# Layer-norm statistics of a two-layer cross-attention: split sums and two fp32r matmuls in place of one fp32 matmul

## What was changed

After the addition GpSimd writes a rounded fp32r copy of the sum and the rest (sum minus copy), and only the rest raises the semaphore that TensorE waits for. TensorE multiplies both with an fp32r matrix of ones into the same accumulator. That matrix is now set by VectorE's memset and is not loaded. Four buffers and three semaphores are added; the scratch for dynamic DMA is set to 1024.

```diff
-        ones = sb("ones", [P, P])
+        ones = sb("ones", [P, P], F32R)
+        zs_hi, zs_lo = sb("zs_hi", [P, TOK], F32R), sb("zs_lo", [P, TOK], F32R)
+        qs_hi, qs_lo = sb("qs_hi", [P, TOK], F32R), sb("qs_lo", [P, TOK], F32R)
...
-            load("ones", ones[:], const("ones"))
...
-            def statistic(out, src, done):
+            def statistic(out, hi, lo, done):
-                pe.matmul(out, ones[:], src, start=True, stop=True).then_inc(done, 1)
+                pe.matmul(out, ones[:], hi, start=True, stop=False)
+                pe.matmul(out, ones[:], lo, start=False, stop=True).then_inc(done, 1)
...
-                    statistic(psF[:, 0, :], sqsum[:], var_ready[0])
+                    statistic(psF[:, 0, :], qs_hi[:], qs_lo[:], var_ready[0])
...
-                    statistic(psF[:, 1, :], zsum[:], mean_ready)
+                    statistic(psF[:, 1, :], zs_hi[:], zs_lo[:], mean_ready)
...
+            dve.memset(f(ones[:]), 1.0 / D).then_inc(ones_set, 1)
...
+            def split_sum(src, total, hi, lo, step, n, done):
+                pool.tensor_tensor(total[:], src[:, 0, :], src[:, 1, :], ALU.add).then_inc(step, 1)
+                wait_alone(pool, gpsimd_passed, (step, n + 1))
+                rounded(hi[:], total[:]).then_inc(step, 1)
+                pool.wait_ge(step, n + 2)
+                pool.tensor_tensor(lo[:], total[:], f(hi[:]), ALU.subtract).then_inc(done, 1)
...
             def residual_sum(t):
                 wait(pool, z1_ready, t.count(KC, KC))
-                pool.tensor_tensor(zsum[:], att[:, 0, :], att[:, 1, :], ALU.add).then_inc(zsum_ready, 1)
+                split_sum(att, zsum, zs_hi, zs_lo, zs_step, t.count(4, 0), zsum_ready)
...
-    nc = bacc.Bacc("TRN2", target_bir_lowering=False, num_devices=1)
+    nc = bacc.Bacc("TRN2", target_bir_lowering=False, num_devices=1, dynamic_dma_scratch_size=1024)
```

More of the change, by code:

```diff
@@ L67 @@
 for _n, _w in (("ident", P), ("center", KC * D), ("select", PAIRS * P), ("tile", HC * KEYS),
-               ("ones", P), ("head", HC), ("spot", KC * HC), ("half", 2 * DH), ("causal", KEYS)):
+               ("head", HC), ("spot", KC * HC), ("half", 2 * DH), ("causal", KEYS)):
     CCOL[_n] = (at, _w)
@@ L96, in constants @@
     part("tile")[MROW:] = np.tile(np.eye(KEYS), (1, HC))
-    part("ones")[:] = 1.0 / D
     part("head")[:] = r[:, None] // DH == np.arange(HC)[None]
@@ L242, in build @@
         set_up = sem("set_up")
+        ones_set = sem("ones_set")
+        zs_step, sq_step = sem("zs_step"), sem("sq_step")
         consts_ready = sem("consts_ready")
@@ L638, in drain_step @@
                     wait(pe, sqsum_ready[1], tv.count(1, 1))
-                    statistic(psF[:, 1, :], zsum[:], var_ready[1])
+                    statistic(psF[:, 1, :], zs_hi[:], zs_lo[:], var_ready[1])
                     for i in range(SUB):
@@ L747, in _ @@
             pe.wait_ge(loaded["ident"], 16)
-            pe.wait_ge(loaded["ones"], 16)
+            pe.wait_ge(ones_set, 1)
             run_steps(pe, step)
@@ L1217, in _ @@
             blocks(1, Tile(0, 0))
+            def split_sum(src, total, hi, lo, step, n, done):
[4 more added lines that the diff above has]
+                pool.tensor_tensor(lo[:], total[:], f(hi[:]), ALU.subtract).then_inc(done, 1)
             def residual_sum(t):
                 wait(pool, z1_ready, t.count(KC, KC))
-                pool.tensor_tensor(zsum[:], att[:, 0, :], att[:, 1, :], ALU.add).then_inc(zsum_ready, 1)
+                split_sum(att, zsum, zs_hi, zs_lo, zs_step, t.count(4, 0), zsum_ready)
             def square_sum(t, src):
                 wait(pool, sq_ready[1], t.count(1, 1))
-                pool.tensor_tensor(zsum[:], src[:, 0, :], src[:, 1, :], ALU.add).then_inc(sqsum_ready[1], 1)
+                split_sum(src, zsum, zs_hi, zs_lo, zs_step, t.count(4, 2), sqsum_ready[1])
             def step(tn, tx, ty, tv, to):
@@ L1244, in step @@
                     wait(pool, sq_ready[0], tx.count(1, 1))
-                    pool.tensor_tensor(sqsum[:], sq[:, 0, :], sq[:, 1, :], ALU.add).then_inc(sqsum_ready[0], 1)
+                    split_sum(sq, sqsum, qs_hi, qs_lo, sq_step, tx.count(2, 0), sqsum_ready[0])
                 if tv is not None:
```

## What the kernel has to compute

```python
# layer 0
o = softmax(mask(q @ k.T * 0.25)) @ v @ Wo.T + bo
x = x + o
mu = mean(x, -1); var = mean((x - mu)**2, -1)
x = (x - mu) / sqrt(var + 1e-5) * gamma + beta
# layer 1, with a causal mask
a = softmax(causal(Q @ K.T / 4)) @ V + x
a = (a - mean(a)) * rsqrt(var(a) + 1e-5) * g + b
out = gelu(a @ W1.T + b1) @ W2.T + b2 + a
```

## The kernel as it stood

| | before |
|---|---|
| median of 3 runs | 616.28 us |
| profiled execution, its span | 617.25 us, 615.3 us |
| TensorE busy | 575.1 us (93%) |
| VectorE busy | 404.0 us (66%) |
| ScalarE busy | 303.6 us (49%) |
| GpSimd busy | 220.5 us (36%), 184 instructions |
| chain that ended last | PE 82%, DVE 12%, ACT 2% |
| mean granted TensorE clock | 0.975 of full speed |

### Its profile

The page is one execution under the profiler, slowest core; times in us unless marked ns, Lnnn a source line. Parts: engine busy times, 40 slices in busy tenths (PEclk is TensorE's granted clock), DMA queues, the critical chain, the costliest instruction groups (busy, mean ns, idle before and its releaser), DMA issues.

```text
span 615.3 us, 7205 instructions
## 1 busy us (share of the span) xinstructions
PE 575.1 (93%) x2608; PEld 381.7 (62%) x2608; DVE 404.0 (66%) x375; ACT 303.6 (49%) x447; POOL 220.5 (36%) x184
## 2 busy tenths in 40 slices
PE   2998996978999999999999999999999999889997
PEld 1656753634765767676766677676757576545776
DVE  0527588288936976398838883797649873869230
ACT  1225441335665266627572566536662667236661
POOL 3442202140263516820461636600653353101843
PEclk9998799878999999999999999999999999999999
DMA  8500100000001000100000000100000000000000
GB/s 269 175 1 1 36 1 8 28 3 0 1 0 38 18 18 2 36 19 19 0 34 3 34 0 0 36 17 17 0 0 17 19 2 0 0 19 16 2 34 35
DMA packets 11916, 14.71 MB, mean 24 GB/s; under 512 B 3569, under 2 KB 7153, under 8 KB 11890
## 3 DMA queue, kind: packets, MB, share of 16 engines
q1 hardware_dynamic: 9632, 13.83, 6.6%
q10 hardware_dynamic: 2258, 0.54, 0.4%
HBM read 10.17 MB, written 4.19 MB: 23 GB/s over the span
## 4 chain that ended last, share of the span: by engine, by line
PE 82%; DVE 12%; ACT 2%; DMA 1%; issue 1%; POOL 0%; ACTq 0%; DVEq 0%
PE psP L390 7%; PE psP L392 7%; PE psP L391 7%; PE psS L524 6%; PE psA L390 5%; PE psA L391 5%; PE psA L392 5%; PE psS L495 4%; DVE rden L1032 3%; PE psF L592 3%; DVE mx L1022 3%; PE psS L531 3%; PE psF L546 2%; PE psP L546 2%; PE psS L526 2%; PE psS L527 2%
## 5 line engine op out<-in xcount | busy, mean ns | idle before, releaser
L1236 POOL TENSOR_TENSOR h_lo<-h_f,h_hi 128x512 fp32r<-128x512 f32 x64 | 88.7, 1388 | 182.1 <-ACT h_hi L814 180.5
L832 ACT ACTIVATE probs<-psS 128x512 f32<-128x512 f32 x128 | 76.6, 598 | 62.6 <-PE psS L531 24.6
L1032 DVE RECIPROCAL rden<-psP 128x512 f32<-128x512 f32 x16 | 53.7, 3355 | 74.6 <-PE psP L549 74.4
L1022 DVE TENSOR_REDUCE mx<-psS 128x8 f32<-128x512 f32 x128 | 82.0, 682 | 14.2 <-PE psS L497 7.5
L1032 DVE RECIPROCAL rden<-psF 128x512 f32<-128x512 f32 x16 | 53.7, 3358 | 22.6 <-PE psF L549 22.5
L812 ACT ACTIVATE h_f<-psP,b1f 128x512 f32<-128x512 f32 x64 | 44.0, 688 | 45.1 <-PE psP L392 41.9
L495 PE MATMUL psS<-kb_hi,q_hi 128*128 128x512 f32 x128 | 57.2, 473 | 6.6 <-DVE mx L1022 5.2
L524 PE MATMUL psS<-q_lo,kb_hi 128*128 128x512 f32 x128 | 57.2, 447 | 0.1
L390 PE MATMUL psP<-n_hi,w_hi 128*128 128x512 f32 x128 | 51.0, 399 | 2.2 <-DVE n_lo L1052 1.1
L392 PE MATMUL psP<-n_hi,w_lo 128*128 128x512 f32 x128 | 50.5, 395 | 0.0
L391 PE MATMUL psP<-n_lo,w_hi 128*128 128x512 f32 x128 | 50.2, 392 | 0.0
(11 more groups left out here) (161 smaller groups left out, 1222.0 us busy)
## 6 DMA issues: line engine op xcount, KB each, us to landing
x_raw<-in_xT SPq DMA_DIRECT2D x8, 512.0 KB, 3.8
outT<-res SPq DMA_DIRECT2D x16, 256.0 KB, 2.0
raw_w<-in_w1T SPq DMA_DIRECT2D x1, 1024.0 KB, 9.7
raw_w<-in_w2T SPq DMA_DIRECT2D x1, 1024.0 KB, 10.9
raw_wk<-in_wkT SPq DMA_DIRECT2D x2, 256.0 KB, 4.5
raw_ctx<-in_ctxT ACTq DMA_DIRECT2D x4, 128.0 KB, 7.1
raw_wq<-in_wqT SPq DMA_DIRECT2D x2, 256.0 KB, 5.4
raw_wv<-in_wvT SPq DMA_DIRECT2D x2, 256.0 KB, 6.7
```

The costliest lines, as they stand in the source:

```text
L832: act.activation(probs[:, p % NPB, :], psS[:, p % 2, :], ACT.Exp, scale=SCALE).then_inc(pr_ready[l], 1)
L1022: dve.tensor_reduce(mx[l][:, i, c * HC:(c + 1) * HC], psS[:, c, :].rearrange("p (h k) -> p h k", k=KEYS), AXX, ALU.max).then_inc(mx_ready[ ...
L1032: dve.reciprocal(rden[:], src[:, 1, :]).then_inc(rden_ready[l], 1)
L1236: pool.tensor_tensor(h_lo[:, g, :], h_f[:, g % NHF, :], f(h_hi[:, g, :]), ALU.subtract).then_inc(h_lo_ready, 1)
```

## Expected

The prediction took TensorE to bound the kernel where the change acts. Six steps' delay of 9.6 us plus 3 in the drain minus 0.8 saved early gave about 12 us more: 628 us, range 619 to 633.

## On the chip

The kernel now needs 3.8% more time.

The changed kernel takes 638.56 us (median of six runs, 635.44 to 640.93) against 614.83 us before (median of six, 610.93 to 616.97). The ratio is 1.0385 with a 95% interval of 1.0335 to 1.0435, so it is slower. The forecast was 628 us, 619 to 633: the direction held, the size did not. The profiled execution took 636.77 us with a span of 634.8 us.

What follows compares the result with a forecast made beforehand.

Steps and rivals of the forecast that it cites:

- the mechanism of the prediction: At layer 1's two statistics: GpSimd's added rounding and subtraction make operands ready 2.0 us later, so TensorE has to wait.
- Slack shorter than the split: Layer 1's mean and squares: slack of 0.63 and 0.52 us against operands 2.0 us later; TensorE waits in both places.
- The length of a split: On GpSimd after each sum: rounding 0.62 us and subtraction 1.24 us, with two hand-overs operands ready 2.0 us later.
- The step's delay: Layer 1 statistics: mean about 1.0 us later, second about 1.6 us later; six such steps, about 9.6 us.
- The saving of the matmuls: On TensorE: two fp32r matmuls take 0.46 us instead of 0.86, giving back 0.40 us per statistic, 9.6 us for 24.
- The rival in the prediction: Later waits take up the delays and TensorE's saving stands in full: 9.6 us off, about 606.7 us; chance of faster 0.09.
- the drain: At the end, GpSimd itself is on the chain; two splits delay the last variance by some 3 us.
- The sum: Whole kernel: 9.6 us for six steps plus 3 for the drain minus 0.8 for early statistics, about 12 us slower.

## Review

### Why the direction was right and the size was not

**The main cause.** The kernel became slower because GpSimd hands the sums over 2.2 to 3.0 us later, and TensorE, which had work almost without a gap, has to wait for them. With the split kept and the old fp32 matmul put back the kernel took 644.35 us; with the two fp32r matmuls kept and the split left out it took 612.34 us, no different from before. The waits of TensorE for the rest parts are 25.8 us in all, where it had waited 0.5 us for the sums before. This was the mechanism of the prediction.

**Slack shorter than the split.** The prediction said that the sums for layer 1's mean and for its squares had 0.63 and 0.52 us to spare and that TensorE would wait in both places, about 1.8 us for the mean. It did: in the five steps with all four stages at work, called the middle steps here, it waited 1.50 to 1.97 us for the mean, and for the squares about 1.8 us in three of them and 0.26 and 0.44 us in two. For layer 0's sum the prediction counted no wait. With that one alone split the time did not move (ratio 0.9998), although its trace has one of two steps 0.48 us longer.

**The length of a split, mis-sized.** The prediction took a rounding and a subtraction with their hand-overs as 2.0 us. For the mean it was 2.2 us (3.47 us from the start of the addition to the end of the subtraction, where the addition alone had been 1.29). For the squares it was 3.0 us in three of the five middle steps (345.90 to 350.20, 4.30 us, against 1.29): the subtraction ran beside a VectorE multiplication that reads two tiles, and took 2.11 us instead of 1.24. In the other two the slowing went the other way round: the subtraction took 1.28 us, and VectorE's multiplication 2.09 and 1.90 us instead of 1.21. The Trainium skill says in GPSIMD Engine Reference, section Specifications, that GpSimd shares its interfaces to SBUF with VectorE and that VectorE instructions with two inputs in SBUF contend with it; the trace agrees, with a subtraction of 1.26 us beside VectorE's reciprocal of one tile and of 2.11 us beside the multiplication.

**The step's delay, mis-sized.** This is the step that failed. The prediction had the mean's statistic end 1.0 us and the second variance's 1.6 us later than before, and gave these 1.6 us to each of six steps. Counted from the start of a step, the mean's ended 1.0 us later in three of the five middle steps and 1.9 and 2.0 us in two; the second variance's ended 2.5 to 3.2 us later. The five steps grew by 3.28 us each. Three kernels with the same split take this apart. With the split and the old fp32 matmul a step took 69.88 us against 66.35 before, at full clock: 3.53 us of lateness. With the two fp32r matmuls and TensorE's waits filled by matmuls that compute nothing it took 69.12 us, also at full clock: 0.76 us less, which is put down to the two matmuls. The changed kernel itself took 69.62 us, with a clock that fell in four of the five: 0.50 us more. Most of the lateness is that of the squares: with only them split a step grew by 2.15 us at full clock, with only the mean split by 0.89 us. VectorE takes up part of the mean's delay, since it is in a 3.34 us reciprocal then and, after TensorE's wait of 1.51 us, stood for only 0.27 us. Nothing is seen to take up that of the squares, whose statistic stands directly ahead of the last row maxima in the program; this explanation is read from one step and not tested.

**The saving of the matmuls.** The prediction counted 0.40 us per statistic, 9.6 us in all, as time that TensorE gives back. Most of it does not reach the time: with the two matmuls and no split a middle step was only 0.25 us shorter instead of 1.2. Behind the mean VectorE goes from one operation to the next, and TensorE, once it is early, waits for its row maxima: 3.4 us over the five steps, against 1.1 us before. That is 0.46 us of a step; where the rest of the 0.95 us stays is not shown. The rival in the prediction, a gain of 9.6 us that stands in full, would not have come true even with slack enough.

**The clock, left out.** The prediction held TensorE at full speed. In four of the five middle steps some matmuls behind a wait came every 0.43 us instead of 0.23, and the granted clock of such a step was 0.98 in place of 1.00. These are the two levels of 1.2 and 2.4 GHz. Ahead of the fall TensorE had stood for about 2.0 us in two of these steps, and for 1.5 us and then 1.8 us in the other two. With both waits filled by matmuls that compute nothing the clock stayed at 1.00 and a step was 0.50 us shorter in the mean: 1.15 us in each step with a fall behind the second wait, and 0.17 and 0.04 us in those with a fall behind the first. In the total time this gain was not resolved (ratio 1.0377 against 1.0385). The spread of the runs is no evidence for it. Runs of the changed kernel at a mean clock of 0.967 to 0.975 took 635.4 to 636.8 us and those at 0.956 to 0.957 took 640.4 to 640.9 us, but runs of the kernel before fall apart in the same way, 610.1 to 612.9 us at 0.983 to 0.986 and 615.3 to 617.6 us at 0.972 to 0.978. The Trainium skill says in TensorE: Matmul & The Clock Gate, section What's actually happening, that the clock has two levels and that recent activity decides between them; the trace agrees on the two levels, with 0.43 and 0.23 us for the same matmul.

**The first step and the drain.** Six steps were counted as alike. The first has no matmuls of the fourth stage to put between the sums and the statistics: its waits were 4.0 and 3.7 us, and it grew by 4.2 us. With the mean alone split it grew by 0.3 us although TensorE waited 3.65 us in it, with the squares alone by 4.5 us (at a clock of 0.88 there, 0.92 before), so most of the 4.2 us goes with the squares. The drain was forecast at 3 us and grew by 3.4 us; both splits lie on the chain there. That the two sizes come so near is in part luck: the clock fell there too (0.98), and with the mean alone split the drain grew by 5.4 us at a clock of 0.96.

**The sum.** Forecast were about 12 us. Measured in the trace are 16.4 us for five steps, 4.2 us for the first, and 3.4 us for the drain: 24.0 us, against 23.7 us between the medians. The failed step is the 1.6 us per step; in its place stand 3.28 us, from a split of the squares that takes 3.0 us or slows VectorE, and, for 0.50 us of it, the clock.

### What to carry to other kernels

Work that is moved ahead of a busy engine is to be measured against the slack of each hand-over, and its durations are to be taken beside what the other engines do at that moment, not from where it stands alone. A shorter instruction on the busiest engine gains nothing in a stretch that another engine fills as well; the busy time of that other engine, and what the first waits for once it is ahead, tell it beforehand. Short waits of TensorE can cost more than their length, as the matmuls behind them may run at half the clock: here 1.15 us in two of five steps.

### What was not expected of the hardware

The granted clock fell after waits of only 1.5 to 2.0 us, in steps where TensorE was busy some 95% of the time (67.01 of 70.34 us). The length of the waits does not tell when: the first middle step of the changed kernel, with waits of 1.50 and 1.80 us, stayed at 1.00. So did three steps of the kernel that splits only the squares, with one wait of 2.16 to 2.29 us each, while in two others a wait of 2.15 or 2.16 us was followed by a fall. With the fp32 matmuls and waits as long in all (26.5 us in 16) it stayed at 1.00 in the five middle steps of the one profile. Why is open.

Where GpSimd's subtraction and VectorE's multiplication of two tiles overlapped in the middle steps of the changed kernel, the one that had started first kept its length (1.21 to 1.28 us), and the other took 1.90 to 2.19 us.

A rounding behind an addition that it waits for starts 0.20 us after the addition ends, and the subtraction 0.08 us after the rounding (338.74 + 0.62 to 339.44). A split of three dependent operations on a tile of 128 x 512 thus takes 3.5 us on GpSimd beside a VectorE reciprocal of one tile and 4.3 us where the subtraction meets a VectorE multiplication of two.
